# A 16-head cross-attention stage reordered into turns of two key blocks, with 32-row shift tiles

**Trace summary.** One profiled execution on the slowest core, in us unless ns is written; L12 is line 12 of the kernel. 1 busy time (PEld: TensorE's weight loads), 2 busy tenths in 40 slices (PEclk: granted clock), 3 DMA queues, 4 the chain that ended last, 5 costly groups with the idle time before them and its releaser, 6 DMA issues. The chain is left out here.

```text
span 4012.2 us, 59136 instructions
## 1 busy us (share of the span) xinstructions
PE 3499.2 (87%) x21362; PEld 2186.5 (54%) x21362; DVE 2214.1 (55%) x3145; ACT 1589.8 (40%) x2266; POOL 1732.7 (43%) x1139
## 2 busy tenths in 40 slices
PE   5999989999999998999999899996454999999788
PEld 4555655555555555555556555553223666666577
DVE  3445456345445545544553563453795888888644
ACT  1333333323323333332333333232344878888422
POOL 2555455445446455554554554464012223232132
PEclk8999999999999999999999999998797999999899
DMA  2010010001001000100100100000112111111110
GB/s 73 28 40 18 14 51 23 14 14 54 14 14 60 14 18 16 49 24 14 51 18 15 50 23 14 14 19 19 65 50 82 33 53 42 54 56 37 44 42 32
DMA packets 173521, 136.91 MB, mean 34 GB/s; under 512 B 7264, under 2 KB 163296, under 8 KB 173280
## 3 DMA queue, kind: packets, MB, share of 16 engines
q1 hardware_dynamic: 173280, 133.69, 10.6%
HBM read 116.89 MB, written 16.78 MB: 33 GB/s over the span
## 5 line engine op out<-in xcount | busy, mean ns | idle before, releaser
L322 POOL TENSOR_TENSOR a_total<-a_total,a_p 128x1024 f32<-128x1024 f32 x384 | 913.4, 2379 | 877.6 <-ACT a_p L657 876.7
L783 DVE TENSOR_REDUCE a_most<-a_mx 128x2 f32<-128x1024 f32 x512 | 627.0, 1225 | 601.0 <-PE a_mx L468 590.6
L657 ACT ACTIVATE a_p<-a_st 128x1024 f32<-128x1024 f32 x512 | 524.5, 1025 | 753.3 <-PE a_st L490 741.3
L503 PE MATMUL a_pv<-a_p,a_v 128*64 128x512 f32 x2048 | 564.4, 630 | 0.1
L1773 DVE CUSTOM_DVE_ANT_0 c_masked<-c_slot,c_penalty 128x1024 f32<-128x1024 f32 x256 | 312.7, 1222 | 32.9 <-PE c_slot L1612 28.1
L322 POOL TENSOR_TENSOR a_total<-a_p 128x1024 f32<-128x1024 f32 x64 | 152.8, 2387 | 373.4 <-ACT a_p L657 373.4
L1691 ACT ACTIVATE c_probs<-c_masked,c_shift 128x1024 f32<-128x1024 f32 x256 | 295.1, 1153 | 47.4 <-DVE c_shift L1773 45.9
L403 PE MATMUL a_turn<-a_wvh,a_cTh 128*128 128x256 f32 x1024 | 304.0, 297 | 1.2 <-ACT a_pair_rows L665 0.7
L1622 PE MATMUL c_tb<-c_ident,c_probs 128*128 128x128 f32 x2048 | 285.1, 282 | 7.3 <-DVE c_pt L1780 6.5
L404 PE MATMUL a_turn<-a_wvl,a_cTh 128*128 128x256 f32 x1024 | 290.7, 284 | 0.0
L405 PE MATMUL a_turn<-a_wvh,a_cTl 128*128 128x256 f32 x1024 | 290.1, 283 | 0.0
(11 more groups left out here) (236 smaller groups left out, 6588.1 us busy)
## 6 DMA issues: line engine op xcount, KB each, us to landing
a_ctx_in<-in_ctx SPq DMA_DIRECT2D x32, 512.0 KB, 7.5
a_wk_raw<-in_L_xattn_Wkv SPq DMA_DIRECT2D x64, 256.0 KB, 2.8
a_wv_raw<-in_L_xattn_Wkv SPq DMA_DIRECT2D x32, 512.0 KB, 3.7
a_wq_raw<-in_L_xattn_Wq SPq DMA_DIRECT2D x64, 128.0 KB, 2.2
c_k_in<-in_ctx SPq DMA_DIRECT2D x16, 512.0 KB, 4.4
c_v<-in_ctx SPq DMA_DIRECT2D x16, 512.0 KB, 3.9
a_xn<-in_x SPq DMA_DIRECT2D x8, 512.0 KB, 5.0
a_xo<-in_x SPq DMA_DIRECT2D x8, 512.0 KB, 4.0
```

Source lines behind the costliest of these rows:

```text
L322: nc.gpsimd.tensor_tensor(total[par][:, :, :], before, p[:, k % RING, :, :], ALU.add).then_inc(sum_done, 1)
L503: mm = nc.tensor.matmul(pv[e * DH:(e + 1) * DH, :], v[(j // 2) % 2][:, k, col:col + DH], p[:, k % RING, e, :], start=False, stop=(k == BLO ...
L657: nc.scalar.activation(p[:, k % RING, :, :], st[k % 2][:, :, :], ACT.Exp, scale=SCALE).then_inc(exp_done, 1)
L783: nc.vector.tensor_reduce(most[:, i // QT, i % QT, :], mx[:, :, :], AX_X, ALU.max).then_inc(mx_free, 1)
```

**Old kernel.**

| what | value |
|---|---|
| median of 3 runs | 4012.24 us (4006.97 to 4014.32) |
| profiled execution, its span | 4014.01 us, 4012.2 us |
| granted TensorE clock, mean | 0.96 of full speed |
| TensorE matmuls, share of the span | 3499.2 us, 87% |
| VectorE, ScalarE, GpSimd, share of the span | 55%, 40%, 43% |
| 60 to 2,780 us: TensorE busy | 2514.38 of 2720.00 us, clock 0.97 |
| 60 to 2,780 us: VectorE, ScalarE, GpSimd busy | 1315.41, 866.31, 1416.11 us |

**Reference program.**

```python
x = x + _L0_xattn_ref(_layernorm(x), ctx_2048, ...)   # x (8, 512, 256), ctx (8, 1024, 512)
# inside: 16 heads of 64, one null key and value besides the 1024 keys
q = split_heads(x @ Wq) * 64 ** -0.5
k, v = split_heads(ctx @ Wkv)           # each with the null row in front
attn = softmax(q @ k.T)                 # 512 x 1025 for each head and batch
out = layernorm(merge_heads(attn @ v) @ Wout) * ln_scale + ln_bias
```

**Change tried.** A turn is now two key blocks. TensorE first runs the shift pass of both blocks as four tiles of 32 rows (the shift columns stand twice in `cols`, at 0 and 32 of each head), then a look, the three products of both blocks, a second look, a fill, the weighted values of both blocks and a second fill. Keys and queries are made two pairs ahead in four buffers each. The transposed shifts and the sums move from `turn` to `mx`. The reciprocal is taken in two halves, in place, and the normalisation of a pair comes two pairs later. To make room, the context has two input buffers instead of four outside the opening and some constants share space with `total`. The diff, cut (the old order of the engines is in the kernel above; the weight loads and splits follow one pair earlier):

```diff
-        kT = [[sb(f"kT{i}{w}", [P, M], F32R) for w in "hl"] for i in range(2)]
-        qT = [[sb(f"qT{i}{w}", [P, S], F32R) for w in "hl"] for i in range(2)]
+        kT = [[sb(f"kT{i}{w}", [P, M], F32R) for w in "hl"] for i in range(4)]
+        qT = [[sb(f"qT{i}{w}", [P, S], F32R) for w in "hl"] for i in range(4)]
...
-        ctx_in = [sb(f"ctx_in{i}", [P, 2, C]) for i in range(4)]
+        ctx_in = [sb(f"ctx_in{i}", [P, 2, C]) for i in range(2)]
...
         @block.tensor
...
             def look(at, j, i):
-                n, t, par = i // QT, i % QT, j % 2
+                n, t = i // QT, i % QT
+                (q, _), (k, _) = qT[j % 4], kT[j % 4]
+                if i == 0:
+                    pe.wait_ge(hi_done, at.split(f"Q{j}") + 1)
                 pe.wait_ge(hi_done, at.split(f"K{j}.{n}") + 1)
-                wait(pe, mx_free, at.pair(j) * CHUNKS + i)
+                wait(pe, mx_free, at.place(f"L{j}.{i}"))
                 for e in range(2):
                     r = slice(e * DH, (e + 1) * DH)
-                    mm = nc.tensor.matmul(mx[:, e, :], qT[par][0][r, t * P:(t + 1) * P], kT[par][0][r, n * 512:(n + 1) * 512],
-                                          start=True, stop=True)
+                    mm = nc.tensor.matmul(mx[:, e, :], q[r, t * P:(t + 1) * P], k[r, n * 512:(n + 1) * 512], start=True, stop=True)
                 mm.then_inc(mx_full, 1)
 
             def turn_rows(at, j):
                 pe.wait_ge(cols_done, at.pair(j) + 1)
-                acquire(at, f"R{j}")
+                wait(pe, mx_free, at.place(f"R{j}"))
                 for t in range(QT):
-                    mm = nc.tensor.transpose(turn[:, t * P:(t + 1) * P], cols[:, t, :, :].rearrange("p e d -> p (e d)"),
+                    mm = nc.tensor.transpose(mx[:, 0, t * P:(t + 1) * P], cols[:, t, :, :].rearrange("p e d -> p (e d)"),
                                              ident[:, :])
-                mm.then_inc(turn_full, 1)
+                mm.then_inc(mx_full, 1)
+
+            def shift_scores(at, j, d):
+                if d == 0:
+                    pe.wait_ge(mx_free, at.place(f"R{j}") + 1)
+                wait(pe, exp_done, at.block(j, 2 * d))
+                for i in range(2):
+                    for e in range(2):
+                        r = slice(e * DH + i * 32, e * DH + i * 32 + 32)
+                        nc.tensor.matmul(st[i][:, e, :], shift_rows[r, :], rows[j % 2][r, :], start=True, stop=False,
+                                         skip_group_check=True)
 
             def scores(at, j, k):
-                i, par, m = k % 2, j % 2, slice(k * P, (k + 1) * P)
-                if k == 0:
-                    pe.wait_ge(turn_free, at.place(f"R{j}") + 1)
-                wait(pe, exp_done, at.block(j, k) - 1)
-                for n, (a, b) in enumerate(((kT[par][0], qT[par][0]), (kT[par][0], qT[par][1]), (kT[par][1], qT[par][0]),
-                                            (None, rows[par]))):
+                (q_hi, q_lo), (k_hi, k_lo), m = qT[j % 4], kT[j % 4], slice(k * P, (k + 1) * P)
+                for n, (a, b) in enumerate(((k_hi, q_hi), (k_hi, q_lo), (k_lo, q_hi))):
                     for e in range(2):
                         r = slice(e * DH, (e + 1) * DH)
-                        left = shift_rows[r, :] if a is None else a[r, m]
-                        mm = nc.tensor.matmul(st[i][:, e, :], left, b[r, :], start=(n == 0), stop=(n == 3))
+                        mm = nc.tensor.matmul(st[k % 2][:, e, :], a[r, m], b[r, :], start=False, stop=(n == 2),
+                                              skip_group_check=True)
                 mm.then_inc(st_full, 1)
 
             def weighted_values(at, j, k):
                 par = j % 2
                 pe.wait_ge(exp_done, at.block(j, k) + 1)
                 if k == 0:
-                    quad = j // 2
-                    pe.wait_ge(turn_free, at.place(f"V{quad}.3") + 1)
+                    pe.wait_ge(turn_free, at.place(f"V{j // 2}.3") + 1)
                     wait(pe, pvs_done, at.pair(j))
                     nc.tensor.matmul(pv[:, :], v0_rows[:, :], rows[par][:, :], start=True, stop=False, skip_group_check=True)
                 for e in range(2):
                                           start=False, stop=(k == BLOCKS - 1), skip_group_check=True)
                 mm.then_inc(pv_done, 1)
 
+            def null_sums(at, j):
+                wait(pe, mx_free, at.place(f"R{j + 2}" if j < 6 or at.more else f"D{j}"))
+                nc.tensor.matmul(mx[:, 1, :], sum_rows[:, :], rows[j % 2][:, :], start=True, stop=False, skip_group_check=True)
+
             def sums(at, j):
-                par = j % 2
                 pe.wait_ge(sum_done, at.pair(j) * ADDS + ADDS)
-                acquire(at, f"D{j}")
-                nc.tensor.matmul(turn[:, :], sum_rows[:, :], rows[par][:, :], start=True, stop=False, skip_group_check=True)
                 for e in range(2):
-                    mm = nc.tensor.matmul(turn[e * DH:(e + 1) * DH, :], ones[:, :], total[par][:, e, :],
+                    mm = nc.tensor.matmul(mx[e * DH:(e + 1) * DH, 1, :], ones[:, :], total[j % 2][:, e, :],
                                           start=False, stop=True, skip_group_check=True)
-                mm.then_inc(turn_full, 1)
+                mm.then_inc(mx_full, 1)
...
+            def between(at, j, d):
+                if j < 6 and d < 2:
+                    keys(at, j + 2, d)
+                elif j < 4:
+                    values(at, j // 2 + 1, 2 * (j % 2) + d - 2)
+                elif j == 4:
+                    values(at, 3, 2 * d - 4)
+                elif not at.more:
+                    pass
+                elif j == 5:
+                    turn_context(at, f"C{d - 2}+", at.b + 1)
+                elif j == 6 and d in (0, 3):
+                    turn_context(at, "C7+" if d else "C3+", at.b + 1)
+                elif j == 6 and d == 1:
+                    keys(at, 8, 0)
+                elif j == 6:
+                    queries(at, 8)
+                elif d == 0:
+                    pe.wait_ge(turn_free, at.place("C7+") + 1)
+                    keys(at, 8, 1)
+                elif d < 3:
+                    keys(at, 9, d - 1)
+                else:
+                    values(at, 4, 2)
+
+            def behind(at, j, d):
+                if j < 6 and d == 0:
+                    queries(at, j + 2)
+                elif j == 1 and d < 3 and at.before:
+                    output(at, f"O{d - 1}", at.b - 1)
+                elif j == 4 and d >= 2:
+                    values(at, 3, 2 * d - 3)
+                elif not at.more:
+                    pass
+                elif j == 5 and d < 3:
+                    turn_x(at, f"X{d - 1}+", at.b + 1)
+                elif j == 5:
+                    turn_context(at, "C2+", at.b + 1)
+                elif j == 6 and d < 3:
+                    turn_context(at, f"C{d + 4}+", at.b + 1)
+                elif j == 6:
+                    values(at, 4, 0)
+                elif j == 7 and d == 0:
+                    null_scores(at, "N+")
+                elif j == 7 and d == 1:
+                    queries(at, 9)
+                elif j == 7:
+                    values(at, 4, 2 * d - 3)
 
             def body(at):
                 for j in range(PAIRS):
+                    for d in range(TURNS):
+                        shift_scores(at, j, d)
+                        if d < 3 and (j < 7 or at.more):
+                            look(at, j + 1, 2 * d + 2)
+                        if d == 3 and (j < 6 or at.more):
+                            look(at, j + 2, 0)
+                        scores(at, j, 2 * d)
+                        scores(at, j, 2 * d + 1)
+                        if d < 3 and (j < 7 or at.more):
+                            look(at, j + 1, 2 * d + 3)
+                        if d == 3 and (j < 6 or at.more):
+                            look(at, j + 2, 1)
+                        between(at, j, d)
+                        if d == 3 and (j or at.before):
+                            null_sums(at, j - 1)
+                        if d == 3 and (j < 7 or at.more):
+                            turn_rows(at, j + 1)
+                        if d == 3 and (j or at.before):
                             sums(at, j - 1)
+                        weighted_values(at, j, 2 * d)
+                        weighted_values(at, j, 2 * d + 1)
+                        behind(at, j, d)
...
         @block.scalar
...
             def body(at):
                 for j in range(PAIRS):
+                    for d in range(TURNS):
+                        exponent(at, j, 2 * d)
+                        exponent(at, j, 2 * d + 1)
+                        between(at, j, d)
+                        if d == 2 and (j < 7 or at.more):
+                            null_exponent(at, j + 1)
+                        if d == 3 and (j < 7 or at.more):
+                            store_rows(at, j + 1)
```

(267 more changed lines are left out.)

218 lines of the change are left out of this document (43 added, 175 removed).

**Effect.** Change in run time: -4.2%.

The changed kernel takes 3839.91 us, median of 4 runs (3839.42 to 3861.59), beside 4013.28 us for the kernel before on the same chips (4006.97 to 4016.83): a ratio of 0.9583, 95% interval 0.9547 to 0.9618, or 173 us less. The profiled execution took 3839.71 us with a span of 3837.9 us; TensorE's mean granted clock is 0.96 as before.

The account below looks back on a forecast made before the run. The prediction took TensorE to bound the kernel from 60 to 2,780 us, busy 2,514 of 2,720 us. Gains of 60 + 80 + 130 less 30, about 240 us, gave 3,770 us, range 3,690 to 3,870 us.

Parts of the forecast that it names:

- net gain of 240 us: Whole kernel: 60 us shift pass, 80 us shape changes and 130 us waits gained, less 30 us new waits.
- The shift pass, 60 us: TensorE's shift pass, 512 times, about 120 us: four 32-row tiles side by side serve two blocks, so 60 us go.
- its 17 for a pair of heads: TensorE's order: a usual pair makes 17 changes of tile shape after, 25 before, each costing about 0.2 us.
- Changes of shape, 50 to 100 us: TensorE's order: 8 fewer changes of tile shape on each of 64 pairs, 50 to 100 us saved.
- Waits, 110 to 150 us to go: TensorE's 206 us idle, at looks, shift columns and elsewhere: wider-spaced looks and earlier operands remove 110 to 150 us.
- New waits of the weighted values: Weighted values follow the same turn's exponentials with only the fill between: 30 to 40 us of new waits.
- The strongest way to end slower: 256 turns: 32-row tiles run serially and exponentials unhidden, costing 435 us against 210 gained, about 4,240 us; slower chance 0.06.

Follow-up runs that it names:

- run 256: Not a follow-up run: part of "the shift pass, run 256 times instead of 512", the number of shift passes in the changed kernel against the kernel before.

**Why the prediction was right, and which of its terms were not.**

**The main cause: TensorE changes its tile shape less often.** A change of shape among matmuls in flight costs TensorE about 0.15 us here, and the new order, which groups two key blocks, has 1,188 changes in the records of the attention where the old one had 1,708. With 383 changes put back by splitting the pairs of weighted values alone, the same matmuls took 61 us more in the weighted values and scores, 0.16 us a change, and the kernel 3,871 us. With 352 more put back by letting a look (the pass whose scores VectorE reduces to a maximum) cut the fills of keys or values in two, TensorE's time without idle rose by another 49 us, 0.14 us a change, and the kernel took 3,928 us: half of the gain of 173 us was undone by order alone, with the operands still made two pairs ahead. With the shift pass alone back on 64-row tiles the passes are those of the kernel before, and 776 changes fewer came with 128 us less, 0.17 us a change. At 0.15 us the 520 changes that the new order saves are 78 us; the shift pass, run 256 times instead of 512 at 0.23 us, is 59 us; together 137 us, beside the 138 us by which TensorE's time without idle fell (2521.1 to 2383.1 us). The other 36 us are idle time (205.6 to 169.6 us). TensorE's clock is not the cause: the granted clock of the stage is 0.97 before and 0.98 after, with 141 and 127 us at the lower of its two levels, and 14 us at half speed are worth 7 us at most.

The agreement of the sum is closer than its terms are known. With the 383 changes put back, TensorE's time without idle rose by 36 us over the whole stage and not by 61 us, chiefly since the looks then came on time. And with both edits the kernel has 1,923 changes, more than the kernel before, and is still 83 us faster. In the profiled runs its attention ends 88 us earlier: 36 us are idle time and 59 us the halved shift pass, less 32 us for 215 changes more, and some 25 us are left over. The fewer stalls (160 instead of 333) may be behind them, and have a part in the 128 us above, since a pass ahead of a stall counts with its whole record of 0.39 us instead of the 0.23 us to the next start, but no run separates that.

**The forecast of 3,770 us, in a range of 3,690 to 3,870 us,** held the measured 3,840 us; of its net gain of 240 us, 173 us came. Two of its terms were wrong, in opposite directions, and one hid part of the other: 110 to 150 us of waits were to go and 36 us went, and 30 to 40 us of new waits were to come and 1.3 us came. Point by point:

- *The shift pass, 60 us, by serving two blocks with one pass of four 32-row tiles:* the size was right, since the four tiles run together. But it is no gain of its own. The tiles bring one more change of shape into each of 256 turns of two key blocks, and with the pass put back on 64-row tiles inside the new order the kernel took 3,844 us, not measurably more: 0.80 us from the shift to the first score instead of 0.77 us. The prediction had counted that change among its 17 for a pair of heads, so its sum stood; read as a price for the 32-row tiles, the term would have misled.
- *Changes of shape, 50 to 100 us:* right. Eight for each of 64 pairs is 512, the records have 520, and they are worth 78 us at 0.15 us each.
- *Waits, 110 to 150 us to go:* this is the term that was mis-sized. Idle time fell by 36 us. The wait for the shift columns went as said (44.6 to 2.0 us). But the looks still wait 85.5 us for the maximum, where 92.9 us were, in 125 stalls instead of 215: fewer and longer. All other stalls together rose from 63 to 81 us.
- *New waits of the weighted values for the exponentials of the same turn, 30 to 40 us:* they did not come. Weighted values and their null row wait 1.3 us for them in the whole stage, in three stalls of at most 0.44 us in the last batch, where no fill stands between.
- *The strongest way to end slower,* 32-row tiles one after another with bare exponentials, failed at both of its conditions: the four tiles start within 0.01 us, and the exponentials cost those 1.3 us.

**Why the looks still wait.** The prediction reckoned with the distance between two looks on TensorE and not with what else VectorE does in between. In the new order GpSimd's work, its adds above all, stands where VectorE works out the shifts: the first of these operations takes 1.06 us on the mean, where it took 0.24 us in the kernel before. Timelines of the changed kernel, 1,139 to 1,151 us, VectorE first, then GpSimd, then the look on TensorE (start, duration; idle before):

```profile
1139.51 0.19 DVE L881 TENSOR_TENSOR a_top<-a_most 128x8 f32<-128x8 f32 x1
1139.74 2.32 DVE L883 TENSOR_TENSOR a_shift<-a_top,a_null_all 128x8 fp32r<-128x8 f32 x1
1142.09 2.29 DVE L885 TENSOR_TENSOR a_z<-a_null_all,a_shift 128x8 f32<-128x8 f32 x1
1144.30 2.41 DVE L887 TENSOR_SCALAR a_cols<-a_shift 128x8 f32<-128x8 f32 x2
```

```profile
1139.64 2.39 POOL L360 TENSOR_TENSOR a_xn<-a_xn,a_lnw 128x1024 f32<-128x1024 f32 x1
1141.99 2.36 POOL L350 TENSOR_TENSOR a_total<-a_total,a_p 128x1024 f32<-128x1024 f32 x1
1144.31 2.37 POOL L364 TENSOR_TENSOR a_xn<-a_xn,a_lnw 128x1024 f32<-128x1024 f32 x1
```

```profile
1150.20 0.79 PE L523 MATMUL a_mx<-a_kT0h,a_qT0h 64*128 64x512 f32 x2 [4.80 <-DVE a_most L876]
```

Operations on 8 columns, 0.16 to 0.17 us at their shortest, take 2.3 us, and the two of the last row 2.41 us together; they end with GpSimd's operation, one after another (1139.74 + 2.32 = 1142.06 us beside 1139.64 + 2.39 = 1142.03 us). The maximum of the look before them stands behind them in VectorE's order, and TensorE stood for 4.80 us ahead of the next look. The Trainium skill, "SBUF — State Buffer", section "Who interferes with whom", says that the port pair shared by VectorE and GpSimd is an exclusive lock, held for a whole instruction, and that the reduction never takes part in it; the trace agrees, since the small operations end with GpSimd's, and the reduction of 1,024 columns from PSUM takes 1.22 us with full adds and with thin ones. These small operations take 128 us in the kernel before and 309 us in the changed one, which has one more of them for each pair (the second copy of the shift). With GpSimd's adds from the second on cut from 512 to 16 columns they take 127 us, and the kernel 3,768 us, 72 us less: in the profiled runs TensorE's idle time falls by 53 us, and its time without idle by 26 us, along with a granted clock of 0.99 instead of 0.98 in the stage. So a part of the expected gain was turned into a new wait of VectorE for GpSimd. The 117 us of idle time that remain even then are not explained by it, and no run separated them.

**What to carry to other kernels.**

Count the changes of tile shape in TensorE's order and price them by the distance from one start to the next, at the edges of a group and inside it; grouping matmuls by shape was worth some 78 us here, beside 59 us for halving the shift passes, and a smaller tile pays only for what is left after the changes it adds. When an order is moved, look at what the other engines will then run at the same time: an operation of VectorE on SBUF can stand for a whole GpSimd operation, and everything in order behind it with it. A wait taken out of the schedule of one engine is gained only as far as the engine that releases it has time to spare.

**What the runs showed of the hardware beyond what was expected.**

A change of tile shape costs 0.14 to 0.17 us, a mean over the shapes that meet here (49 us for 352 changes, 61 us for 383 in the passes that were moved, 128 us for 776); over the whole stage, with looks that came on time, the 383 cost 36 us. One between 32-row and 64-row tiles is not cheaper, since 256 of them weighed nearly as much as 256 passes of 0.23 us: TensorE's time without idle is 2383.1 us with 32-row tiles and 2392.8 us with 64-row tiles, 10 us for the 59 us of passes. The Trainium skill, "TensorEngine Tiling (Array Packing)", section "Key Properties", says that a change of tiling mode drains TensorE; the trace agrees as far as it goes, since the starts stand 0.33 to 0.43 us apart at a change instead of 0.23 us, and it adds the price. The records overlap even there, and their ends are modelled, so the draining itself is not seen.

A stall can cost more than its length. After one of 2.56 us the granted clock of 1,203.1 to 1,208.0 us is 0.65, and passes stand 0.43 us apart, which is the lower level of 1.2 GHz, where they are 0.23 us apart at the upper one of 2.4 GHz. This is one case and no rule: the clock also fell at 1,320.6 us, with no stall in the 8 us before, shortly after 24 matmuls of 16 columns each. Timeline of TensorE in the changed kernel (start, duration; idle before):

```profile
1203.16 0.50 PE L454 MATMUL a_turn<-a_xTh,a_wqh 128*128 128x512 f32 x1 [2.56 <-DVE a_kT2l L849]
...
1206.60 0.63 PE L549 MATMUL a_st<-a_qT0l,a_kT0h 64*128 64x512 f32 x2
1207.03 0.63 PE L549 MATMUL a_st<-a_qT0h,a_kT0l 64*128 64x512 f32 x2
...
1208.15 0.39 PE L549 MATMUL a_st<-a_qT0h,a_kT0l 64*128 64x512 f32 x2
1208.38 0.40 PE L523 MATMUL a_mx<-a_kT1h,a_qT1h 64*128 64x512 f32 x2
```
